# Graph-attention softmax with destinations on partitions, and zero matmuls as stages begin

### What does this kernel compute?

```python
h = (x @ W).reshape(n, H, C)
al_s = jnp.einsum('nhc,hc->nh', h, a_src)
al_d = jnp.einsum('nhc,hc->nh', h, a_dst)
e = jax.nn.leaky_relu(al_s[src] + al_d[dst], 0.2)
emax = jax.ops.segment_max(e, dst, num_segments=n)
w = jnp.exp(e - emax[dst])
denom = jax.ops.segment_sum(w, dst, num_segments=n)
alpha = w / denom[dst]
out = jax.ops.segment_sum(h[src] * alpha[:, :, None], dst, num_segments=n)
return out.reshape(n, H * C) + bias
```

### What does the change do?

The softmax now has destinations on partitions throughout. VectorE adds the penalty and the spread source terms into a ring of SBUF tiles while it finds the maximum; ScalarE takes both exponentials from that tile, with the destination terms as per-partition bias; VectorE takes the maximum of the two, and GpSimd multiplies by the counts. PE then turns the 16 blocks of a head by transposes, in two pairs of source tiles, and ScalarE copies each pair out of PSUM (`turned`) before the product may read it. `spread_dst` and the multiply by counts on VectorE go. The product leaves PSUM by a copy (`sums_out`) and is divided afterwards on VectorE. The last steps of x @ W (one in the first layer, four in the second) now follow the first two spreads, and output transposes are made head by head. Apart from this, each of six stages begins with five matmuls of zeros on PE, and the stage ahead of the graph layers has six and five of them after its two sets of transposes (`filler`).

Cut to its core; most of the lines that it takes away (they stand in the code above) are left out here.

```diff
+def filler(pe, cx, bank, count):
+
+
+    for _ in range(count):
+        pe.matmul(cx.ps[:, bank, :], cx.zero_r[:, 0:P], cx.zero_r[:], start=True, stop=True)
...
-            dve.tensor_scalar(cx.pen[:, n, :], cx.pen[:, n, :], 0.0, -BIG, ALU.is_equal, ALU.mult)
+            dve.tensor_scalar(cx.cnt[:, n, :], cx.pen[:, n, :], 0.0, -BIG, ALU.is_equal, ALU.mult)
...
         transposes(pe, cx, att, CT, sem["att"], sem["tr"])
+        filler(pe, cx, 4, 6)
...
         transposes(pe, cx, z, CT, n1.s_out, sem["tr2"])
+        filler(pe, cx, 4, 5)
...
+    counts, penalty = cx.pen, cx.cnt
...
+    MID = kt + CT - 1 if kt == CT else kt + CT
...
+    @block.gpsimd
+    def _(pool):
+        for i in range(H1 * NT):
+            q, n = i // NT, i % NT
+            pool.wait_ge(sem["m"], i + 1)
+            pool.tensor_tensor(ring[:, q % 2, n, :], ring[:, q % 2, n, :], counts[:, n, :], ALU.mult).then_inc(sem["p"], 1)
+
...
+        def largest(q, n):
+
+            dve.wait_ge(sem["asb"], q + 1)
+            if q >= 2:
+                dve.wait_ge(sem["tp"], 2 * (q - 1))
+            dve.tensor_tensor_reduce(out=ring[:, q % 2, n, :], in0=penalty[:, n, :], in1=ps[:, q % 2, :], scale=1.0,
+                                     scalar=-BIG, op0=ALU.add, op1=ALU.max, accum_out=mx[:, n, q:q + 1]
+                                     ).then_inc(sem["mx"], 1)
...
+        def numerators(q, n):
+
             i = q * NT + n
+            dve.wait_ge(sem["e"], 2 * (i + 1))
+            dve.tensor_tensor(ring[:, q % 2, n, :], ex[:, i % 2, :], ring[:, q % 2, n, :], ALU.max).then_inc(sem["m"], 1)
+
+        def outputs(q, lo, hi):
+
+            i = q * NT + hi
+            dve.wait_ge(sem["raw"], i)
+            dve.reciprocal(rd[:, q, lo:hi], raw[:, q % 2, lo:hi, C1]).then_inc(sem["rd"], hi - lo)
+            dve.wait_ge(sem["rd"], i)
+            dve.tensor_tensor(o[:, lo:hi, q * C1:(q + 1) * C1], raw[:, q % 2, lo:hi, 0:C1],
+                              rd[:, q, lo:hi].unsqueeze(2).to_broadcast([P, hi - lo, C1]), ALU.mult
+                              ).then_inc(sem["o"], hi - lo)
...
+        if kt == CT:
+            for n in range(NT):
+                logits(0, n)
+                if n % 2:
+                    split.vector(dve, kt + 2 + n // 2, kt + 3 + n // 2)
+            for n in range(NT):
+                largest(0, n)
+            logits(1, 0)
+            logits(1, 1)
+            for n in range(NT):
+                numerators(0, n)
+            logits(1, 2)
+            logits(1, 3)
+            for n in range(NT):
+                largest(1, n)
+        else:
+            for n in range(NT):
+                logits(0, n)
+                split.vector(dve, kt + 2 + n, kt + 3 + n)
+            largest(0, 0)
+            largest(0, 1)
+            split.vector(dve, kt + 6, kt + 7)
+            largest(0, 2)
+            largest(0, 3)
+            numerators(0, 0)
+            split.vector(dve, kt + 7, kt + 8)
+            for n in range(1, NT):
+                numerators(0, n)
+            for n in range(NT):
+                largest(1, n)
+            for n in range(NT):
+                logits(1, n)
+        for n in range(NT):
+            numerators(1, n)
+        for q in range(2, H1):
+            for n in range(NT):
+                largest(q, n)
+            outputs(q - 2, 0, NT)
+            for n in range(NT):
+                numerators(q, n)
...
+        def exponentials(q, n):
+
+            i = q * NT + n
+            act.wait_ge(sem["dd"], 2 * (q + 1))
+            if i >= 2:
+                act.wait_ge(sem["m"], i - 1)
+            act.activation(ex[:, i % 2, :], ring[:, q % 2, n, :], ACT.Exp, bias=dd[:, 0, n, q:q + 1]).then_inc(sem["e"], 1)
+            act.activation(ring[:, q % 2, n, :], ring[:, q % 2, n, :], ACT.Exp, bias=dd[:, 1, n, q:q + 1], scale=0.2
+                           ).then_inc(sem["e"], 1)
+
+        def turned(q, pair):
+
+            if q >= 2 and pair == 0:
+                act.wait_ge(sem["agg"], NT * (q - 1))
+            act.wait_ge(sem["tp"], 2 * q + pair + 1)
+            act.activation(pr[:, q % 2, 2 * pair:2 * pair + 2, :], ps[:, 2:4, :], ACT.Copy).then_inc(sem["pr"], 1)
+
+        def sums_out(q):
+
+            if q == 0:
+                act.wait_ge(sem["al"], 4 * NT * H1 // 2)
+            if q >= 2:
+                act.wait_ge(sem["o"], NT * (q - 1))
             for n in range(NT):
+                act.wait_ge(sem["agg"], q * NT + n + 1)
+                act.activation(raw[:, q % 2, n, 0:C1 + 2], ps[:, 4 + n, 0:C1 + 2], ACT.Copy).then_inc(sem["raw"], 1)
...
+        if kt == CT:
+            for n in range(NT):
+                exponentials(0, n)
+                features(NT + n)
+            turned(0, 0)
+            turned(0, 1)
+        else:
+            split.scalar(act, kt + 6, kt + 7)
+            exponentials(0, 0)
+            exponentials(0, 1)
+            split.scalar(act, kt + 7, kt + 8)
+            exponentials(0, 2)
+            exponentials(0, 3)
+            for pair in range(2):
+                features(NT + 2 * pair)
+                features(NT + 2 * pair + 1)
+                turned(0, pair)
+        for n in range(NT):
+            exponentials(1, n)
+        sums_out(0)
+        turned(1, 0)
+        turned(1, 1)
+        for n in range(NT):
+            exponentials(2, n)
+        turned(2, 0)
+        sums_out(1)
+        turned(2, 1)
+        for n in range(NT):
+            exponentials(3, n)
+        turned(3, 0)
+        sums_out(2)
+        turned(3, 1)
         act.wait_ge(sem["small"], 48)
+        rectified(0)
+        sums_out(3)
...
+        filler(pe, cx, 7, 5)
...
+        split.tensor(pe, 0, MID, s_mm=sem["mm"])
...
+        def turn(q, pair):
+
+            pe.wait_ge(sem["p"], NT * (q + 1))
+            if q or pair:
+                pe.wait_ge(sem["pr"], 2 * q + pair)
+            for s in (2 * pair, 2 * pair + 1):
+                for n in range(NT):
+                    m = pe.transpose(ps[:, 2 + s % 2, n * P:(n + 1) * P], ring[:, q % 2, n, s * P:(s + 1) * P],
+                                     cx.ident[:])
+            m.then_inc(sem["tp"], 1)
+
+        def sums(q, pair):
+
+            pe.wait_ge(sem["pr"], 2 * q + pair + 1)
+            for n in range(NT):
+                if pair == 0 and q == 0:
+                    pe.wait_ge(sem["h"], NT + n + 1)
+                if pair == 0 and q:
+                    pe.wait_ge(sem["raw"], NT * (q - 1) + n + 1)
+                for s in (2 * pair, 2 * pair + 1):
+                    m = pe.matmul(ps[:, 4 + n, 0:C1 + 2], pr[:, q % 2, s, n * P:(n + 1) * P], h[:, s, q, 0:C1 + 2],
+                                  start=(s == 0), stop=(s == NT - 1))
+                if pair == 1:
+                    m.then_inc(sem["agg"], 1)
...
+        spread(0)
+        spread(1)
+        split.tensor(pe, MID, 2 * kt, s_mm=sem["mm"])
         pe.wait_ge(sem["ones"], 1)
+        turn(0, 0)
+        turn(0, 1)
+        sums(0, 0)
+        spread(2)
+        spread(3)
+        sums(0, 1)
+        turn(1, 0)
+        turn(1, 1)
+        sums(1, 0)
+        turn(2, 0)
+        sums(1, 1)
+        turn(2, 1)
+        sums(2, 0)
+        turn(3, 0)
+        sums(2, 1)
+        turn(3, 1)
+        sums(3, 0)
+        pe.wait_ge(sem["mx"], NT * H1)
+        out_transposes(0)
+        sums(3, 1)
+        pe.wait_ge(sem["pr"], 2 * H1)
+        for q in range(1, H1):
+            out_transposes(q)
```

More of the change, by code:

```diff
@@ L1178, with gat_output, gat @@
 W_ = C1 + 4
-def gat_output(h_mem):
-    return h_mem[:, 0:HT * N].rearrange("p (k n) -> p k n", k=HT)
-def gat(cx, st, tag, W, kt, xT, h_mem, spare, a_src, a_dst, b, s_w, w_count, x_in):
+def gat_output(ring):
+    return ring[:].rearrange("p r n c -> p (r n) c")
+def gat(cx, st, tag, W, kt, xT, h_mem, ring, a_src, a_dst, b, s_w, w_count, x_in):
     nc, io = cx.nc, cx.io
@@ L1192, in gat @@
     h = h_mem[:].rearrange("p (n q c) -> p n q c", n=NT, q=H1)
-    outT = gat_output(h_mem)
-    al_b = spare[:, 0:H1 * N].rearrange("p (q n) -> p q n", q=H1)
+    outT = gat_output(ring)
     o = W.rearrange("p k n -> p (k n)")[:, 0:NT * HID].rearrange("p (n c) -> p n c", n=NT)
+    counts, penalty = cx.pen, cx.cnt
     b_c = cx.sb(tag + "b_c", [P, HT], F32, tmp)
     al = cx.sb(tag + "al", [P, NT, 2, H1], F32, tmp)
-    als2 = cx.sb(tag + "als2", [P, NT, H1], F32, tmp)
     junk_al = cx.sb(tag + "junk_al", [P, 2, C1], F32, tmp)
-    junk = cx.sb(tag + "junk", [P, 2, N], F32, tmp)
+    ex = cx.sb(tag + "ex", [P, 2, N], F32, tmp)
     mx = cx.sb(tag + "mx", [P, NT, H1], F32, tmp)
@@ L1204, in gat @@
     dd = cx.sb(tag + "dd", [P, 2, NT, H1], F32, tmp)
[L1205 to L1209, removed]
+    rd = cx.sb(tag + "rd", [P, H1, NT], F32, tmp)
+    with ExitStack() as first:
+        parts = cx.sb(tag + "parts", [P, 8 * C], F32R, first)
     pr = cx.sb(tag + "pr", [P, 2, NT, N], F32, tmp)
-    a_b = pr[:, 1].rearrange("p (a k) c -> p a (k c)", a=2)
-    rd = cx.sb(tag + "rd", [P, NT * H1], F32, tmp)
```

(150 more changed lines are left out.)

### What did one profiled run look like?

How to read it: one execution, slowest core, us unless ns; L and a number is a source line. 1 busy time by engine, 2 the same in 40 slices (tenths; PEclk the granted TensorE clock), 3 DMA queues, 4 the chain that set the end, 5 groups by cost and what they waited for, 6 DMA issues and landing times. The chain is left out here.

```text
span 1160.0 us, 12876 instructions
## 1 busy us (share of the span) xinstructions
PE 965.3 (83%) x4321; PEld 747.6 (64%) x4324; DVE 760.1 (66%) x1473; ACT 628.7 (54%) x820; POOL 436.9 (38%) x360
## 2 busy tenths in 40 slices
PE   2977878899679688798876897789999999999953
PEld 2745366555457577686765676567877887787742
DVE  6575964565356568448856455557787788788656
ACT  2464366111135346544642443588889888889551
POOL 5775777777100000000000000665666666663020
PEclk9988988799879897999898898889999999999986
DMA  6178156966500150000022205788877877783010
GB/s 217 41 267 313 32 180 210 326 195 190 139 1 0 44 211 1 16 22 1 1 97 75 82 1 191 141 165 217 161 137 148 163 148 136 150 162 54 0 28 36
DMA packets 60847, 136.27 MB, mean 117 GB/s; under 512 B 17280, under 2 KB 17280, under 8 KB 58112
## 3 DMA queue, kind: packets, MB, share of 16 engines
q0 software_dynamic: 28320, 52.54, 24.7%
q1 hardware_dynamic: 29840, 77.89, 19.0%
q10 hardware_dynamic: 2640, 5.24, 1.3%
HBM read 105.60 MB, written 30.05 MB: 117 GB/s over the span
## 5 line engine op out<-in xcount | busy, mean ns | idle before, releaser
L1660 POOL DMA_INDIRECT wB<-xa_dram,src_i x64 | 112.5, 1757 | 517.7 <-DMA xa_dram<-xab 430.8
L186 PE MATMUL ps<-parts 128*128 128x512 f32 x792 | 198.5, 412 | 42.1 <-DVE parts L173 40.8
L186 PEld LDWEIGHTS ps<-parts 128*128 128x128 f32 x792 | 157.2, 201 | 82.9 <-DVE parts L173 25.8
L1821 PE MATMUL ps<-oh,m_hl 128*128 128x512 f32 x512 | 124.8, 396 | 1.1 <-DVE m_hl L1735 1.1
L1669 POOL DMA_INDIRECT wB<-xb_dram,dst_i x64 | 105.0, 1640 | 23.5 <-issue 19.2
L1821 PEld LDWEIGHTS ps<-oh,m_hl 128*128 128x128 f32 x512 | 93.9, 188 | 20.6 <-DVE m_hl L1735 2.0
L143 PE MATMUL ps<-W2h,hh 128*128 128x512 f32 x256 | 102.0, 398 | 3.1 <-DVE hl L1724 3.1
L143 PE MATMUL ps<-W2h,hl 128*128 128x512 f32 x256 | 101.3, 396 | 0.0
L143 PE MATMUL ps<-W2l,hh 128*128 128x512 f32 x256 | 101.3, 396 | 0.0
L854 PE MATMUL ps<-xT,local_f 128*128 128x512 f32 x140 | 78.9, 654 | 6.0 <-DVE xT L690 5.7
L605 POOL DMA_INDIRECT s<-s_dram,pair_i x70 | 71.3, 1018 | 30.5 <-issue 21.0
(11 more groups left out here) (350 smaller groups left out, 2053.3 us busy)
## 6 DMA issues: line engine op xcount, KB each, us to landing
ec_dram<-ec SPq DMA_DIRECT2D x16, 1024.0 KB, 4.4
wB<-ec_dram SPq DMA_DIRECT2D x32, 512.0 KB, 6.7
s_dram<-wB SPq DMA_DIRECT2D x4, 2048.0 KB, 7.6
wB<-in_L_gnn_W_dram SPq DMA_DIRECT2D x4, 2048.0 KB, 13.6
wA<-in_L_gnn_W_dram SPq DMA_DIRECT2D x2, 2048.0 KB, 9.9
wB<-in_L_gnn_W_dram SPq DMA_DIRECT2D x1, 4096.0 KB, 14.9
wA<-in_L_gnn_W_dram SPq DMA_DIRECT2D x3, 1024.0 KB, 10.9
wA<-in_L_gnn_Wfc_dram SPq DMA_DIRECT2D x1, 2048.0 KB, 19.7
```

The costliest lines, as they stand in the source:

```text
L186: m = pe.matmul(self.ps[:, bank + n, :], a[:, i % 2, 0, cols], b[:, i % 2, 1, :], start=first and j == 0, stop=last and j == 2)
L1660: pool.indirect_dma_start(g[:, k % G, u, :], None, st["xa_dram"], Offset(ap=cx.src_i[:, B * k + u:B * k + u + 1], axis=0), compute_op=ALU. ...
L1821: m = pe.matmul(ps[:, 4 + c, :], a[:, 1 - r, u, c * P:(c + 1) * P], oh[:, 1 - r, u, :], start=False, stop=False)
```

### What were the times without the change?

| What | Value |
|---|---|
| Time, median of 3 | 1157.45 us (1154.08 to 1162.32) |
| The profiled execution: time / span | 1162.06 us / 1160.0 us |
| Mean granted TensorE clock | 0.921 |
| PE, VectorE, ScalarE, GpSimd busy | 83%, 66%, 54%, 38% of the span |
| First `gat`: first matmul of x @ W / start of the first product | 404.00 us / 449.73 us |
| Second `gat`: the same | 492.14 us / 558.58 us |
| PE busy in 430 to 450 us, granted clock | 11.57 of 20 us, 0.67 |
| PE busy in 540 to 560 us, granted clock | 10.50 of 20 us, 0.83 |
| GpSimd busy in 340 to 700 us | 0 |

### Did it help?

The kernel now needs 2.1% more time.

The changed kernel takes 1182.64 us (median of 4, 1182.5 to 1185.61), the kernel before 1157.31 us. The ratio is 1.0214, with a 95% interval of 1.0185 to 1.0243: slower by some 25 us.

A forecast was written before the change was run, and what follows sets the result against it. In the attention layers PE set the pace before; a serial chain per head was to set it after. 1157 + 34 (chains) - 5 (x @ W steps hidden) - 8 (zeros) = 1178 us, range 1158 to 1196.

The forecast's parts named there:

- one chain of a head: Attention layers: each head a serial chain, about 16 us against 8.75 for later heads; about 17 us lost per layer.
- GpSimd's multiply: Softmax: about 1.5 us each; alternates with VectorE's maxima, about 8 us per head for four of each.
- half a product and two turns: PE's part of a head's chain: two half turns 1.9 us, half a product 3.6 us.
- my terms for exponentials, maxima and multiplies: Start of a head's chain: first pair of exponentials about 1.3 us, then four maxima and four multiplies about 8 us.
- last four steps of x @ W: Second attention layer: four steps hide behind the start of the softmax, taken as 5 us back.
- the earlier distances between heads: Attention layers: some 13 us for the earlier heads, against 8.75 before.
- 34 - 5: Both attention layers: 34 us lost to the chains, 5 us back from x @ W steps in the second.
- The zeros: Matmuls of zeros where PE is cold: about 1 us gained in each of eight places, 8 in all.
- The other side: Whole kernel: no GpSimd-VectorE hindrance, chain hidden, zeros give 2 us per place; near 1148 us; no chance of its own given.

### Why was the prediction right, with two terms mis-sized and some luck in the sum?

The forecast was 1178 us, slower, with a range of 1158 to 1196; 1182.6 us were measured, 25 us above the kernel before. The main cause is the order of ScalarE's and TensorE's (PE's) programs in the new softmax, which lets nearly nothing of one head overlap the next; a new order of the same instructions took 22.9 us away.

**The main cause: an order that makes one chain of a head.** I argued that ScalarE takes the next head's exponentials only after it has copied the previous head's turned tiles, and that these wait for GpSimd, two turns and half a product, so that nothing of one head overlaps the next head's exponentials but the other half product. That held. From head 2's first exponential to head 3's it took 16.7 us in the first layer and 16.5 in the second, where it took 8.7 us before. With the same instructions ordered so that ScalarE takes the next head's exponentials before it copies the turned tiles, the distance was 10.9 us in both layers and the kernel took 1159.8 us, which can't be told from before. So the order costs 22.9 us. It is not the whole of what the new softmax costs: the kernel before with the same matmuls of zeros took 1150.8 us, 31.9 us less than the changed kernel, and 9.0 us of that are left in the new order. They can lie in the new form's work or its split over engines; no run separates these.

**GpSimd's multiply is a link of the chain, worth about half as much.** I took the maxima and multiplies of a head to alternate, about 8 us, after 1.3 us of exponentials. Measured from the first exponential to the end of the last multiply: 8.6 us. With the multiply put on VectorE the same part took 6.8 us, and the kernel 1171.3 us instead of 1182.6. No run has both this and the new order, so it isn't shown how far the two gains, 11 and 23 us, add up. The Trainium skill, in SBUF — State Buffer, section "Who interferes with whom", says that VectorE and GpSimd share a pair of ports that is locked for a whole instruction, that a VectorE operation with two inputs in SBUF contends with GpSimd's reads, and that one with at most one input in SBUF, outside VectorE's two-port modes, does not. The trace of the new order agrees: a maximum of two SBUF tiles begun 0.46 us after a multiply of 1.26 us took 1.36 us where one alone takes 0.69, and the search for the largest term, with one input in PSUM, took 0.67 us beside a multiply of 1.27.

**Mis-sized: half a product and two turns, taken at full clock.** I put 3.6 us for the half product and 1.9 for both turns. They took 4.3 and 2.8 (1.76 and 1.08) in the chain, because PE had waited 6.1 us and the granted clock had fallen to its lower level, 1.2 GHz (0.50 in the turn). With matmuls of zeros in PE's wait the turn took 1.09 instead of 1.97 us, the half product 3.65, and a head's distance fell from 16.7 to 15.4 us. The error was hidden: my terms for exponentials, maxima and multiplies were 0.7 us too long together, and the sum of "about 16" came close to 16.7. A run with the two turns of head 2 drawn together, half a product taken out from between them, showed it too: 14.8 us to the next head where 13.1 was expected, both turns being at the low clock.

**Layer by layer.** I forecast 17 us lost in the first layer and 12 in the second, whose last four steps of x @ W would hide behind the start of the softmax. The profiles have 17.0 (113.08 - 96.10) and 10.6 (119.67 - 109.04). That 17 was met so closely is in part luck. I put the earlier distances between heads at 13 us and the later at 16, against 8.75. In the first layer the three distances between first exponentials were 18.3, 13.1 and 16.7 us (10.2, 9.1 and 8.7 before), 20.1 us more in sum; head 0's first exponential came 8.8 us sooner after the transposes that open the layer (34.95 against 43.79 us), and from head 3's to the layer's end it took 5.7 us more (30.06 against 24.32). Neither the sooner start nor the longer end was a term of mine for that layer, and the first distance was 5 us too short. In the second layer the first product did start earlier, 59.0 us after the layer's first matmul against 66.4. The new softmax without any of the added zeros cost 29.2 us (ratio 1.0252, 1.0227 to 1.0277) where my terms gave 34 - 5 = 29.

**The zeros: the sum held, the even spread over places did not.** I expected 8 us, 1 us in each of eight places. Added alone to the kernel before they gave 8.9 us (ratio 0.9923, 0.9898 to 0.9949); taken out of the changed kernel they cost it 6.4 us. In the changed kernel nearly all of it came behind the attention layers, where it took 552.7 us with the zeros and 558.8 without (552.5 to 557.2 in the profiles of the four experiments that kept them), and there in some places only. The stage right behind the attention layers has its first 48 matmuls in 11.17 us, against 12.69 in the changed kernel without zeros and 12.54 in the kernel before, and the last stage in 11.17 against 12.87 and 13.55 (1104.59 to 1118.14, with its waits). The two-layer stage that follows right behind the first of these gains nothing: 13.41 against 12.95 and 12.78.

**The other side.** My strongest case for a faster kernel, 1148 us, needed a chain that is hidden. The order that hides a good part of it comes to 1159.8 us with the zeros in, 9 us above the old softmax with the same zeros, 1150.8 us. So in the one better order that was run the new form is still not the better one.

### What carries over to other kernels?

When work moves to more engines, write down for one unit of work (here a head) which instruction of each engine's program stands between its start and the start of the next unit: a copy or a half product placed ahead of the next unit's first instruction puts every other engine's latency into the period. The whole kernel's busy shares hardly showed the loss (PE 83% before and 82% after); the distance between the same instruction of two heads did, and so did the stretch between them, in which PE was busy for 8.74 of 8.74 us before and for 10.6 of 16.7 after. Price the matmuls behind a wait like the 6.1 us here at the clock that the profile shows after such waits, and add zeros only where they end right ahead of real matmuls, and never more than the wait holds.

### What did the runs show of the hardware that I had not expected?

Matmuls of zeros hold a clock, and these didn't raise a fallen one. Ahead of the stage behind the attention layers five of them took 1.40 us, the granted clock was 1.00 in that stretch, 0.59 us of idle time followed, and the first 48 matmuls took 11.17 us. Ahead of the stage after it PE's clock was already 0.50, five took 2.47 us, 4.44 us of idle time followed, and the matmuls took 13.41 us. Other profiles part the two conditions. In the run with zeros ahead of the turns the five zeros of that same later stage ran at full clock, 1.40 us, but 5.77 us of idle time followed, and the matmuls took 14.02 us (the last two rows). And at the start of the first attention layer, in the run of the new order, five zeros met the lower clock (2.47 us, 0.50), only 0.99 us of idle time followed, and the matmuls took 13.12 us.

```profile
626.23 1.40 PE L151 MATMUL ps<-zero_r 128*128 128x512 f32 x5 [1.69 <-PEq L69]
628.22 11.17 PE L193 MATMUL ps<-parts 128*128 128x512 f32 x48 [0.59 <-DVE parts L180]
...
660.06 2.47 PE L151 MATMUL ps<-zero_r 128*128 128x512 f32 x5 [0.80 <-PEq L69]
666.98 13.41 PE L193 MATMUL ps<-parts 128*128 128x512 f32 x48 [4.44 <-DVE parts L180]
...
657.25 1.40 PE L151 MATMUL ps<-zero_r 128*128 128x512 f32 x5 [0.80 <-PEq L69]
664.43 14.02 PE L193 MATMUL ps<-parts 128*128 128x512 f32 x48 [5.77 <-DVE parts L180]
```

The same instructions met another clock from execution to execution. With the same zeros ahead of it, the first 48 matmuls of the first layer took 11.15 us in one kernel and 13.12 to 13.34 in four others. The clock differed already at the zeros: the five took 1.40 us in the first and 2.47 us in the other four. Even that doesn't settle it: in the changed kernel they took 1.39 us, 2.06 us of idle time followed as in the fast one (2.05), and yet the first 72 matmuls took 19.58 us against 17.0. A profile's difference of 2 us at the start of a stage is no evidence for a change made elsewhere, and neither is the length of the stages in front of it.
